# A transformer-like tower on one core: products with the features as four 64x64 float32 tiles, and the first pair's inverse root by Newton steps on GpSimd

### Which function is being tuned?

```python
h = tok(x, W)                                   # patches of 16, DFT, product
z = layernorm(h)
keys, queries, values = z @ Wk, z @ Wq, z @ Wv
alr = sigmoid(z @ Wlr + blr) * 0.1
# net(Ws, bs, v): for i in 0, 1: v = v + silu(v @ Ws[i] + bs[i])
gWs, gbs = grad(sum(mean((net(Ws, bs, keys) - values) ** 2) * alr))
nWs, nbs = adamw_step(Ws, gWs), adamw_step(bs, gbs)
h = h + net(nWs, nbs, queries)
h = h + ffn(layernorm(h), route_id, ...)        # 64 -> 128, two layers with routed experts, -> 64
```

### Which lines change?

Each product with the features is now made of four float32 matmuls of a 64x64 weight and 256 columns: the tile of rows h and columns r of the array takes partitions 64h to 64h+63 of the features and writes partitions 64r to 64r+63 of the bank. The two halves h of one product write the same bank and are kept apart by a semaphore; matmuls of another product with the other h are issued between them. The features are kept once, in float32 (`xT`), in another order of the tiles. The learning loop of TensorE is unrolled. The inverse root of the first pair's layer norm is computed by GpSimd with three Newton steps from an integer start value, and parts of the first pairs' layer norm and of the choice of experts stand in other steps of the retrieval loop.

```diff
-    ("wk_bd", 128), ("wv_bd", 128), ("wq_bd", 128), ("w1_bd", 128), ("w1t_bd", 128),
+    ("wk_dd", D), ("wv_dd", D), ("wq_dd", D), ("w1_bd", 128), ("w1t_bd", 128),
...
-        x_hi = sb("x_hi", [128, B * COLS], F32R)
-        x_lo = sb("x_lo", [128, B * COLS], F32R)
+        xT = sb("xT", [128, B * COLS])
+        x2_hi, x2_lo = (sb(n, [128, 2, NJ, 2 * V], F32R) for n in ("x2_hi", "x2_lo"))
...
-        z_w, k_w, v_w, q_w, r_w = (sb(n, [128, 2, 128], F32R) for n in ("z_w", "k_w", "v_w", "q_w", "r_w"))
+        z_w, r_w = (sb(n, [128, D]) for n in ("z_w", "r_w"))
...
-            def product(out, weight, i, stop=True):
-
-
-                mm(out, weight[1], cols(x_hi, i), start=True, stop=False)
-                mm(out, weight[0], cols(x_lo, i), start=False, stop=False)
-                return mm(out, weight[0], cols(x_hi, i), start=False, stop=stop)
+            def part_product(out, weight, i, h, done):
+
+                part = slice(D * h, D * h + D)
+                for r in range(2):
+                    last = mm(out[D * r:D * r + D, h * COLS // 2:(h + 1) * COLS // 2], weight[part],
+                              xT[part, bass.ds(i * COLS + r * (COLS // 2), COLS // 2)], start=True, stop=True,
+                              skip_group_check=True)
+                last.then_inc(done, 1)
...
-                    for t in range(TILES):
-                        last = tr(P_X[:, 128 * t:128 * t + 128], xh[:, k, 128 * t:128 * t + 128], w["ident"])
+                    for m in range(TILES):
+                        at_tile = 128 * (2 * (m % 2) + m // 2)
+                        last = tr(P_X[:, at_tile:at_tile + 128], xh[:, k, 128 * m:128 * m + 128], w["ident"])
...
-                    product(A_Z0[:, :], pair_of(z_w), i).then_inc(z0_done, 1)
+                    part_product(A_Z0, z_w, i, 0, z0_half)
+                if real(i - 1):
+                    if since(i, 2):
+                        pe.wait_ge(dd_done, i - 1)
+                    part_product(A_V, w["wv_dd"], i - 1, 1, v_half)
+                if real(i):
                     if since(i, 1):
                         pe.wait_ge(y1k_done, i)
-                    product(A_K[:, :], pair_of(k_w), i).then_inc(k_done, 1)
+                    part_product(A_K, w["wk_dd"], i, 0, k_half)
+                    pe.wait_ge(z0_half, i + 1)
+                    part_product(A_Z0, z_w, i, 1, z0_done)
                 if real(i - 1):
-                    if since(i, 2):
-                        pe.wait_ge(dd_done, i - 1)
-                    product(A_V[:, :], pair_of(v_w), i - 1).then_inc(v_done, 1)
+                    pe.wait_ge(v_half, i)
+                    part_product(A_V, w["wv_dd"], i - 1, 0, v_done)
+                if real(i):
+                    pe.wait_ge(k_half, i + 1)
+                    part_product(A_K, w["wk_dd"], i, 1, k_done)
...
-            steps(pe, 2, 2, learn, done=2)
-
-            def queries(i, par):
-                product(R_Q[par][:, :], [q_w[:, part] for part in range(2)], i).then_inc(rq_done, 1)
+            for i in range(2, B + 2):
+                learn(i, i % 2)
+
+            wq = w["wq_dd"]
...
-            for i in range(2):
-                queries(i, i)
+            part_product(R_Q[0], wq, 0, 0, rq_half)
+            part_product(R_Q[1], wq, 1, 1, rq_half)
+            pe.wait_ge(rq_half, 2)
+            part_product(R_Q[0], wq, 0, 1, rq_done)
+            part_product(R_Q[1], wq, 1, 0, rq_done)
             pe.wait_ge(learn_dve, 8)
             mm(A_K[:, 0:D], w["wqt_dd"][0:64], params[0:64, 0:D], start=True, stop=True).then_inc(learn_pe, 1)
-            pe.wait_ge(learn_dve, 12)
-
+            pe.wait_ge(learn_dve, 9)
+            part_product(R_Z0[0], r_w, 0, 0, rz0_half)
+            part_product(R_Z0[1], r_w, 1, 1, rz0_half)
+            pe.wait_ge(rz0_half, 2)
+            part_product(R_Z0[0], r_w, 0, 1, rz0_done)
+            part_product(R_Z0[1], r_w, 1, 0, rz0_done)
 
             def first_layer(i):
-                if i >= 2:
-                    pe.wait_ge(p0_done, i - 1)
-                product(R_Z0[i % 2][:, :], [r_w[:, part] for part in range(2)], i).then_inc(rz0_done, 1)
-                if i >= 2:
-                    pe.wait_ge(y1_done, i - 1)
-                    queries(i, i % 2)
+                if i < 2:
+                    return
+                z_bank, q_bank = R_Z0[i % 2], R_Q[i % 2]
+                pe.wait_ge(p0_done, i - 1)
+                part_product(z_bank, r_w, i, 0, rz0_half)
+                pe.wait_ge(y1_done, i - 1)
+                part_product(q_bank, wq, i, 1, rq_half)
+                pe.wait_ge(rz0_half, i + 1)
+                part_product(z_bank, r_w, i, 1, rz0_done)
+                pe.wait_ge(rq_half, i + 1)
+                part_product(q_bank, wq, i, 0, rq_done)
...
-                if i in (11, 13):
-                    turn(0, (i - 11) // 2)
+                if i in (12, 14):
+                    turn(0, (i - 12) // 2)
...
-                    f(cols(x_hi, i - 2), P_X[:, :], ACT.Copy).then_inc(hi_stored, 1)
+                    f(cols(xT, i - 2), P_X[:, :], ACT.Copy).then_inc(stored, 1)
...
-                if i == 9:
-                    root_pair(0)
-                if i in (7, 12):
-                    square_pair(i // 12)
+                if i in (6, 13):
+                    square_pair(i // 13)
...
-                    dve.wait_ge(hi_stored, i - 1)
-                    tt(cols(x_lo, i - 2), P_X[:, :], cols(x_hi, i - 2), ALU.subtract).then_inc(stored, 1)
...
-            for part, at_h in blocks:
-                nc.vector.tensor_copy(r_w[part, 0, at_h], A_K[part, 0:D]).then_inc(learn_dve, 1)
-            dve.wait_ge(learn_dve, 10)
-            for part, at_h in blocks:
-                tt(r_w[part, 1, at_h], A_K[part, 0:D], r_w[part, 0, at_h], ALU.subtract).then_inc(learn_dve, 1)
+            nc.vector.tensor_copy(r_w[:, :], A_K[:, 0:D]).then_inc(learn_dve, 1)
...
             def sum_squares(p):
                 dve.wait_ge(squared2, p + 1)
+                if p == 1:
+                    dve.wait_ge(rate2_done, 1)
+                elif p >= 2:
+                    dve.wait_ge(rooted2, p - 1)
+                reduce(stats[:, 1, 0], sq2, AX.X, ALU.add).then_inc(sq_summed2, 1)
+
+            def scale_pair(p):
                 if p >= 1:
                     dve.wait_ge(rooted2, p)
-                reduce(stats[:, 1, 0], sq2, AX.X, ALU.add).then_inc(sq_summed2, 1)
-
-            def scale_pair(p):
-                dve.wait_ge(rooted2, p + 1)
-                nc.vector.reciprocal(stats[:, 3, 0], stats[:, 2, 0]).then_inc(rate2_done, 1)
+                    nc.vector.reciprocal(stats[:, 3, 0], stats[:, 2, 0]).then_inc(rate2_done, 1)
                 dve.wait_ge(rate2_done, p + 1)
                 dve.wait_ge(centred2, p + 1)
                 if p >= 1:
                     dve.wait_ge(turned2, 2 * p)
-                tt(xh2, cen2, each(stats[:, 3, 0]), ALU.mult).then_inc(normed2, 1)
+                    tt(xh2, cen2, each(stats[:, 3, 0]), ALU.mult).then_inc(normed2, 1)
+                else:
+                    stt(xh2, cen2, D ** 0.5, each(stats[:, 3, 0]), ALU.mult, ALU.mult).then_inc(normed2, 1)
...
-                if i in (5, 7, 13):
-                    sum_pair((5, 7, 13).index(i))
-                if i in (6, 11):
-                    centre_pair(i // 11)
-                if i in (8, 15):
-                    sum_squares(i // 15)
+                if i in (5, 9):
+                    sum_pair(i // 9)
+                if i in (6, 12):
+                    centre_pair(i // 12)
+                if i in (7, 14):
+                    sum_squares(i // 14)
                 if i == 10:
                     scale_pair(0)
-                if i in (12, 14):
-                    turned_low(0, (i - 12) // 2)
+                if i in (13, 15):
+                    turned_low(0, i // 15)
...
+            def inverse_root():
+                square_sum, rate = stats[:, 1, 0], stats[:, 3, 0]
+                half, t = newton[:, 0], newton[:, 1]
+                done = [0]
+
+                def step(op):
+                    op.then_inc(newton_step, 1)
+                    done[0] = done[0] + 1
+                    pool.wait_ge(newton_step, done[0])
+
+                pool.wait_ge(sq_summed2, 1)
+                step(ts(t, square_sum, D * LN_EPS, None, ALU.add))
+                step(ts(rate.bitcast(I32), t.bitcast(I32), -0.5, float(0x5F3759DF), ALU.mult, ALU.add))
+                step(ts(half, t, -0.5, None, ALU.mult))
+                for n in range(3):
+                    step(tt(t, rate, rate, ALU.mult))
+                    step(tt(t, t, half, ALU.mult))
+                    step(ts(t, t, 1.5, None, ALU.add))
+                    if n < 2:
+                        step(tt(rate, rate, t, ALU.mult))
+                tt(rate, rate, t, ALU.mult).then_inc(rate2_done, 1)
+
             for i in range(B):
                 retrieved(i)
-                if i == 11:
```

(82 more changed lines are left out.)

### What does the profiler show before the change?

How to read it: one execution, slowest core, us unless ns; L and a number is a source line. 1 busy time by engine, 2 the same in 40 slices (tenths; PEclk the granted TensorE clock), 3 DMA queues, 4 the chain that set the end, 5 groups by cost and what they waited for, 6 DMA issues and landing times.

```text
span 431.3 us, 7294 instructions
## 1 busy us (share of the span) xinstructions
PE 398.7 (92%) x2221; PEld 266.9 (62%) x2221; DVE 280.2 (65%) x440; ACT 241.2 (56%) x436; POOL 172.8 (40%) x240
## 2 busy tenths in 40 slices
PE   4999999999998789999999867997878999999995
PEld 4455555545544557767777645664557778787785
DVE  1156566566566598888888854665788877877332
ACT  2144344344344878778778604684686565666541
POOL 1411211312212234534533602433797568666640
PEclk9999999999999799999999999998999999999997
DMA  8977777776740000000000000221000010110101
GB/s 335 370 260 266 287 267 239 286 286 242 265 174 0 0 2 2 1 0 0 0 0 0 0 2 0 86 80 45 2 2 26 24 52 24 50 42 34 49 30 69
DMA packets 7513, 42.02 MB, mean 97 GB/s; under 512 B 834, under 2 KB 834, under 8 KB 3010
## 3 DMA queue, kind: packets, MB, share of 16 engines
q1 hardware_dynamic: 7490, 41.74, 26.4%
HBM read 37.54 MB, written 4.19 MB: 97 GB/s over the span
## 4 chain that ended last, share of the span: by engine, by line
PE 77%; issue 7%; DVE 6%; POOL 5%; ACT 2%; DMA 1%; POOLq 1%; ACTq 0%; DVEq 0%
PE bank L405 13%; PE bank L558 12%; PE bank L376 10%; PE bank L574 7%; POOL arena L1178 4%; PE bank L455 3%; PE bank L481 3%; PE bank L378 3%; PE bank L592 3%; PE bank L464 2%; PE bank L347 2%; PE bank L349 2%; PE bank L348 2%; PE bank L477 2%; PE bank L388 2%
## 5 line engine op out<-in xcount | busy, mean ns | idle before, releaser
L1183 POOL TENSOR_TENSOR arena<-hT,W 128x129 f32<-128x129 f32 x128 | 59.4, 495 | 31.2 <-DVE arena L1092 26.4
L558 PE MATMUL bank<-arena 128*128 128x256 f32 x256 | 59.8, 386 | 3.9 <-DVE arena L1057 1.5
L405 PE MATMUL bank<-arena,patch_w 128*128 128x512 f32 x128 | 57.6, 592 | 0.0
L558 PEld LDWEIGHTS bank<-arena 128*128 128x128 f32 x256 | 45.0, 189 | 13.4 <-ACT arena L796 5.0
L376 PE MATMUL bank<-arena,patch_w 128*128 128x512 f32 x96 | 48.4, 614 | 0.8 <-DVE patch_end L834 0.8
L1140 POOL COPY hT<-arena 128x512 f32 (+1 forms) x16 | 9.8, 610 | 98.2 <-DVE arena L881 98.2
L1161 POOL TENSOR_TENSOR arena<-arena 128x512 f32<-128x512 f32 x16 | 20.7, 1294 | 58.9 <-ACT arena L710 58.9
L643 ACT ACTIVATE arena<-arena 128x512 f32<-128x512 f32 x16 | 10.1, 629 | 58.0 <-DVE arena L852 58.0
L796 ACT ACTIVATE arena<-bank,arena 128x256 f32<-128x256 f32 x64 | 26.5, 471 | 27.7 <-PE bank L558 27.7
L405 PEld LDWEIGHTS bank<-arena,patch_w 128*128 128x128 f32 x128 | 23.1, 190 | 23.4 <-issue 23.4
L1178 POOL TENSOR_TENSOR arena<-hT,arena 128x512 f32<-128x512 f32 x16 | 20.7, 1294 | 40.4 <-ACT arena L734 40.3
(11 more groups left out here) (178 smaller groups left out, 935.7 us busy)
## 6 DMA issues: line engine op xcount, KB each, us to landing
arena<-x SPq DMA_DIRECT2D x32, 1024.0 KB, 4.8
out<-arena SPq DMA_DIRECT2D x16, 256.0 KB, 2.0
hT<-experts SPq DMA_DIRECT2D x2, 1096.5 KB, 5.3
W<-pack SPq DMA_DIRECT2D x1, 1123.0 KB, 10.2
hT<-tokw SPq DMA_DIRECT2D x1, 580.0 KB, 3.9
route_sb<-route SPq DMA_DIRECT2D x1, 0.2 KB
```

Of the source, the lines that this page charges most:

```text
L405: last = mm(P_EVEN[:, :], patch_w[:, t, 1:3].rearrange("p a b -> p (a b)"), xm[:, 0, :, t], start=(t == 0), stop=(t == HALF - 1))
L558: last = mm(E_H[out_at + g // 2][:, (g % 2) * GC:(g % 2 + 1) * GC], wuse[:, l, n % 2 * GROUPS + g, 0:HID], hid[:, g * GC:(g + 1) * GC], st ...
L1183: last = tt(wuse[:, l, n % 2 * GROUPS + g], wr[:, l, bass.ds(e, 1)].rearrange("p o n -> p (o n)"), w[("ws0", "ws1")[l]], ALU.add)
```

### How long did it take before?

| what | us |
|---|---|
| median of 3 runs | 432.05 (431.97 to 435.68) |
| profiled execution, time | 433.2 |
| profiled execution, span | 431.3 |
| PE busy | 398.7 (92%) |
| DVE busy | 280.2 (65%) |
| ACT busy | 241.2 (56%) |
| POOL busy | 172.8 (40%) |

### What was predicted before the run?

It took TensorE's work and the cycle through Silu, y1k, dz1 and Z0 to bound learning rounds, and GpSimd's sum the retrieval. Gains of 2 + 1 + 3 + 3 - 1.5 = 7.5 us gave 424.5 us, range 414 to 436.

### Faster or slower?

| kernel | median, us | lowest to highest | runs |
|---|---|---|---|
| before | 432.58 | 429.52 to 435.68 | 10 |
| changed | 453.47 | 450.73 to 458.13 | 10 |

What follows compares the result with a forecast made beforehand.

Steps and rivals of the forecast that it cites:

- The tiles overlap: TensorE's learning loop: if four tiles run at once, three feature products are three rounds, 1.3 us plus waits for the halves.
- strongest way to the other side: Learning loop: row halves don't overlap, Z0 ends 1 us later in 16 rounds, 444 us; slower by over 1% given 0.16.
- TensorE gains 0.8 us per round: Learning loop: three products fall from about 2.2 us to 1.3 us plus waits; TensorE gains some 0.8 us per round.
- The learning round falls from 6.37 to 6.26 us: Learning loop's cycle from Silu to the next Z0: 6.26 against 6.37 us, counted as 0.1 to 0.2 per round, 2 in 16.
- The transitions give 1 us: Around the learning loop: split operations leave the two transitions, counted as a gain of 1 us.
- Retrieval gains 3 us by shorter products: Retrieval loop: TensorE gains 0.5 us per step, VectorE's wait for GpSimd's sum stays; counted 0.2 us per step, 3 us.
- 3 us from table loads and a wait, 1.5 us back for Newton: Retrieval: two 1.28 us ScalarE table loads and a TensorE wait go, 3 us; Newton's steps delay GpSimd's sums, 1.5 us back.
- The moved steps: Retrieval: only the later transposes were counted, taking out a TensorE wait, within the 3 us shared with the table loads.

### Why was the prediction wrong?

The prediction was 424.5 us, the measured time 453.5 us. The main cause has two parts of like size, each shown by a kernel that has it alone: the four-tile products alone take 442.1 us (+10.1), the moved steps with Newton's root alone 443.6 us (+11.6). The first makes each round of the learning loop wait longer for Z0, and the loop is a cycle through Z0; the second makes the engines of the retrieval loop wait for each other.

In what follows, a round is one batch in the learning loop, dz1's product is the 128x128 float32 product (`w1t_bd`) that ends the round's backward part, and GpSimd's 16 sums, one per step, mark the steps of the retrieval loop.

**The tiles overlap: right.** The forecast's strongest way to the other side, row halves that don't overlap and 444 us, did not happen; that the products alone took 442.1 us, near to it, is chance. 24 records of three products took 1.73 us. The Trainium skill, page "TensorEngine Tiling (Array Packing)", section "Tiling Modes", says that different tiles can load weights and multiply in parallel; by it the trace agrees.

**TensorE gains 0.8 us per round: mis-sized.** From the end of dz1's product to the start of the next transposes the three old products took 1.94 us (199.67 to 201.61), the tiles take 1.66 us (202.47 to 204.13), a gain of 0.3 us. The forecast counted the first product's 0.73 us three times, 2.2 us, and put three rounds of tiles at 1.3 us with the waits left open. The halves of one product wait for each other, so that a second half starts 0.72 us after the first, not 0.43. The same page of the Trainium skill, section "Restrictions and Gotchas", says that different row tiles cannot access one PSUM bank at the same time and that software must order them. The wait is that order; how the kernel would run without it was not tried.

**The learning round falls from 6.37 to 6.26 us: this step failed.** The forecast saw that the round is a cycle through Silu and that Z0 comes later. It summed 6.26 us: 3.65 us from Silu to dz1 on VectorE, 0.1 us to the transposes, 0.45 + 0.86 us of transposes and product, 1.2 us to the next Silu. In the changed kernel, from the Silu at 197.02 to the one at 203.81, these are 3.66, 0.27, 1.52 and 1.34 us (1.47 in the round before), 6.79 us in all. What the sum left out is TensorE's own way round the cycle: its transposes for dz1 stand in its queue behind Z1's product, which waits for y1k and so for Silu, and behind 32 small gradient products. In that round y1k was ready at 198.7; Z1's product ran from 198.84 to 199.94, the gradient products to 201.02, the transposes and dz1's product to 202.47. dz1 itself had been ready since 200.68, so this way and not VectorE's closed the round. The kernel before was balanced: TensorE was busy for 14.00 of 14.00 us there (193 to 207 us), and the cycle ran just under it: y1k was ready 0.6 us before TensorE came to Z1's product (201.87 and 202.48). Delaying Z0 alone, by taking K's product first with the same work for TensorE, cost 7.1 us (439.1 us). The delay from dz1's product to Silu, the mean of two rounds, and the average round went together: 0.80 and 6.38 us before, 1.40 and 6.69 us with the change, 1.50 and 6.77 us with K first. So it is the time until Z0 is ready that counts, and the change lengthened it. Over 15 rounds that is 4.7 us, where the forecast had a gain of 2 us.

**The transitions give 1 us: the opposite came.** Around the 15 rounds the learning stage took another 2.3 us longer (0.7 ahead of them, 1.6 from the last round to the parameter step's reciprocal); what makes it was not looked into. With the products alone, the stretch from the parameter step to the sixth sum took 3.8 us longer, with the moved steps alone it did not change. In it the granted clock stood at 0.57 on average over 20 us, against 1.00 before. No term of the forecast was for the clock. That the clock makes the 3.8 us is not isolated. It is argued from matmuls that last longer there (0.42 against 0.30 us for the same transpose), and from two kernels with the same instructions up to the sixth sum: the products alone took 24.0 us for the stretch at a mean clock of 0.75, with Newton's root behind it 25.3 us at 0.70.

**Retrieval gains 3 us by shorter products: nothing came.** With the products alone, two steps of the loop take 294.71 - 289.00 = 5.71 us; before it was 286.61 - 280.88 = 5.73 us. The chain through Z1, Silu, GpSimd's sum and VectorE sets them. The forecast named that chain and still took 0.2 us a step off it.

**3 us from table loads and a wait, 1.5 us back for Newton: no gain came.** The forecast priced the operations and not their places. The 15 Newton operations, each waiting for the one before, take 5.1 us between two of GpSimd's sums, on which VectorE waits in every step. With every step in its old place, Newton's root in place of ScalarE's cost 1.3 us by the medians (443.4 against 442.1 us, not clear of the spread) and 2.4 us between the sums; the changed kernel with ScalarE's root took 450.6 us, 2.9 us less. The loads did go, and so did TensorE's wait of 3.2 us ahead of the first pair's transposes, but a longer one took its place: in the changed kernel TensorE stands idle 5.2 us ahead of the second layer's product, for VectorE, which had waited 4.0 us for GpSimd's sum behind Newton's operations. The Trainium skill, page "ScalarE: Activation LUTs", section "What ACT_TABLE_LOAD costs", gives about 1283 ns for a load and 2.66 us with a drain. The trace has 1.28 us for the load, and ScalarE's next operation starts 0.02 us behind it (286.55 + 1.28, then 287.85); here the measurement decides, and there is no drain in it.

**The moved steps: left out altogether, apart from the wait that they were to remove. This failed too.** With products and Newton kept and every step in its old place, the kernel took 443.4 us, so the places alone cost 10.1 us. Of this, 3.0 us are the square in step 6: ScalarE then waits 3.25 us for a centring that VectorE does in the same step, and every engine waits behind it; with the square and its sum one step later the kernel took 450.5 us. Some 7 us are left. In the profiled executions 4.2 us of them stand in the last three sums (13.2 against 9.0 us) and 0.8 us behind; the rest is hidden there, since that execution with the old places was the longest of its five and lost 1.5 us ahead of the sixth sum. They come from the late transposes and weights together with the second pair's steps: either group put back alone gave 453.6 and 457.1 us. Which single step of them makes the wait stays open.

### What carries over to other kernels?

Before making an operation cheaper in total, look at when its first result is ready: in a loop that is balanced between an engine's work and a cycle through several engines, four overlapping tiles with a wait between their halves can finish more work per us and still deliver the first product later. Price a step that is moved between in-order queues by what it waits for in its new place; a square put in the same step as the centring that feeds it stops a whole pipeline, and moved steps should be tried one group at a time and together. Price a chain of tiny dependent operations by its count: each of the 15 here cost 0.34 us, of which most were busy for 0.2 to 0.26 us (no other size was run).

### What did the runs show of the hardware that was not expected?

- Four 64x64 float32 tiles on TensorE run at once, with two rows of tiles reading different features: 24 records in 1.73 us.
- 15 dependent operations on GpSimd of 128x16 elements took 5.1 us, 0.34 us each, though most are busy for 0.2 to 0.26 us; the first was busy for 0.76 us.
- After the waits at the end of the learning stage, the granted clock stood at its lower level (0.50) for most of 20 us in all seven kernels whose products were tiles (0.51 to 0.58 on average from 256 to 276 us), and at 1.00 over the same stretch with only the steps moved, 0.91 with only K's product ahead. Tiles are not needed for the fall: with K's product ahead and no tiles it was at 0.50 from 262 to 264 us too, but back at 1.00 by 266, while in the changed kernel it was low from about 259 to 275 us. TensorE had been idle as much in the kernel before, which did not fall (busy for 0.52 of 2 us from 250 to 252, against 0.66 from 256 to 258 in the changed kernel, just ahead of its fall). What keeps it low so long was not tested.
- The same idle time of 2.77 us in step 6 left the clock up in the changed kernel (the next L550 took 1.12 us) and was followed by a slower L550 of 1.79 us with the root on ScalarE, and with the late steps put back the granted clock was 0.50 from 292 to 296 us, so one profiled execution does not price such a stretch well:

```profile
295.91 1.79 PE L550 MATMUL bank<-arena,n_bd 128*128 128x512 f32 x2 [2.77 <-DVE arena L999]
```
